# A decoder layer on one core: a new order of the small stages between attention and experts

## The edit

On PE, the third and fourth out products move up between the gate steps, the fourth ahead of the second gate step; the transposes of the first half's normed rows (`back(0, 5)`) move ahead of the sixth out product and the seventh score product; and the last score product, `qk(7)`, moves behind the first expert's products. On ACT and DVE the fourth block's `rows(3)` moves one stage up; on DVE `back(0, 5)` and `back(0, 6)` each move ahead of the `rows` call before them. The warm-up matmuls are 2, 5 and 6 in place of 3, 3 and 4, at other places.

```diff
@@ PE_AT
-         (22, 1): [("back", 0, 8), ("outs", 6), ("back", 0, 9), ("outs", 7)], (28, 1): [("back", 1, 5)],
+         (22, 1): [("qk", 7), ("back", 0, 8), ("outs", 6), ("back", 0, 9), ("outs", 7)], (28, 1): [("back", 1, 5)],
...
-WARM = (3, 3, 4)
+WARM = (2, 5, 6)
@@ tail() of ACT
                 rows(2)
                 outs(1)
                 front(1, 2)
+                rows(3)
                 front(1, 3)
-                rows(3)
                 outs(2)
                 outs(3)
@@ tail() of DVE
                 rows(2)
                 front(1, 2)
                 front(1, 3)
+                rows(3)
                 front(1, 4)
-                rows(3)
                 front(1, 5)
...
                 head(0, 0, 6)
+                back(0, 5)
                 rows(5)
-                back(0, 5)
+                back(0, 6)
                 rows(6)
-                back(0, 6)
                 back(0, 7)
@@ tail() of PE
                 of_rows(1)
                 qk(3)
+                outs(2)
+                front(1,
+                3)
+                outs(3)
+                front(1,
+                4)
                 stay_warm(WARM[0])
                 front(1,
-                3)
-                stay_warm(WARM[1])
-                front(1,
-                4)
-                outs(2)
-                front(1,
                 5)
-                outs(3)
                 ex(4)
                 qk(4)
                 ex(5)
+                stay_warm(WARM[1])
                 outs(4)
                 qk(5)
                 ex(6)
-                outs(5)
-                qk(6)
                 stay_warm(WARM[2])
                 back(0,
                 5)
+                outs(5)
+                qk(6)
                 ex(7)
-                qk(7)
                 back(0,
                 6)
```

More of the change, by code:

```diff
@@ L1545, in at @@
             def at(s, place):
-                stages = dict(front=front, of_context=of_context, of_rows=of_rows, outs=outs, back=back)
+                stages = dict(front=front, of_context=of_context, of_rows=of_rows, outs=outs, back=back, qk=qk)
                 for stage, *which in PE_AT.get((s, place), ()):
```

## The computation

```python
x = x + hyperbolic_attention(layernorm(x))          # 16 heads of 8, 8 sequences of 128 rows
x = x + mlstm(layernorm(x), ctx, ctx)               # 4 heads of 32, gates from [q, k, v]
x = x + moe(layernorm(x))                           # 8 experts of 256, top 2 of 8

# mlstm, per sequence and head
log_fg = log_sigmoid(fg);  cs = cumsum(log_fg)
log_D  = where(causal, cs_i - cs_j + ig_j, -inf)
D      = exp(log_D - max(log_D))
C      = (q @ k.T / sqrt(32)) * D
h      = (C / (maximum(abs(sum(C)), exp(-max_log_D)) + 1e-6)) @ v
out    = (h - mean(h)) * rsqrt(var(h) + 1e-6) * scale

# moe, per row
probs  = top-2 softmax(x @ router.T), renormed
y      = sum_e probs_e * (silu(x @ gate_e + b) * (x @ up_e + b)) @ down_e + probs @ down_b
```

## Where the time went without the edit

| | before |
|---|---|
| time, median of 3 runs | 247.17 us (246.69 to 248.42) |
| profiled execution: time | 249.05 us |
| profiled execution: span, granted clock | 246.5 us, 0.834 |
| PE busy, share of the span | 196.2 us, 80% |
| DVE busy | 189.1 us, 77% |
| ACT busy | 157.6 us, 64% |
| POOL busy | 112.2 us, 46% |

### One profiled run, no edit

How to read it: one execution, slowest core, us unless ns; L and a number is a source line. 1 busy time by engine, 2 the same in 40 slices (tenths; PEclk the granted TensorE clock), 3 DMA queues, 4 the chain that set the end, 5 groups by cost and what they waited for, 6 DMA issues and landing times. The chain is left out here.

```text
span 246.5 us, 6372 instructions
## 1 busy us (share of the span) xinstructions
PE 196.2 (80%) x2330; PEld 152.0 (62%) x2330; DVE 189.1 (77%) x532; ACT 157.6 (64%) x319; POOL 112.2 (46%) x151
## 2 busy tenths in 40 slices
PE   0797343668687787698899967989999998999994
PEld 0363132456465565487666535578889887898884
DVE  5889879999999999999787488382877844656554
ACT  2499969999999998876436453362555758332320
POOL 9830345694656444636960600130577556643000
PEclk9999955575959657755579996897999999999999
DMA  4304584867285069300030000000000000100001
GB/s 124 92 2 111 162 213 119 225 156 191 70 280 180 11 180 338 87 3 3 1 162 13 1 0 0 0 0 3 0 3 3 0 3 0 43 1 3 0 0 44
DMA packets 28251, 17.41 MB, mean 71 GB/s; under 512 B 11572, under 2 KB 26300, under 8 KB 27964
## 3 DMA queue, kind: packets, MB, share of 16 engines
q1 hardware_dynamic: 28220, 17.01, 24.7%
HBM read 12.03 MB, written 4.92 MB: 69 GB/s over the span
## 5 line engine op out<-in xcount | busy, mean ns | idle before, releaser
L1391 DVE SCALAR_TENSOR_TENSOR dist_mem<-P,gub,dist_mem 128x512 f32<-128x512 f32 x32 | 23.7, 749 | 25.3 <-ACT dist_mem L882 25.0
L882 ACT ACTIVATE dist_mem<-P,gub 128x512 f32<-128x512 f32 x32 | 21.8, 687 | 30.8 <-PE P L1496 30.8
L602 POOL TENSOR_SCALAR m_gt<-dist_mem 128x640 uint8<-128x640 f32 x16 | 29.2, 1824 | 6.9 <-issue 5.0
L1496 PE MATMUL P<-cf,dist 128*128 128x128 f32 x80 | 24.1, 384 | 8.1 <-ACT shift L766 8.1
L1496 PEld LDWEIGHTS PO<-proj_mem,dist_mem 128*128 128x128 f32 x244 | 29.4, 192 | 1.0
L1496 PE MATMUL PO<-proj_mem,dist_mem 128*128 128x128 f32 x244 | 30.0, 276 | 0.0
L1496 PE MATMUL P<-xhi,whi 128*128 128x512 f32 x64 | 27.2, 425 | 1.2 <-DVE dist_mem L1391 1.1
L652 POOL TENSOR_TENSOR wlo<-wgu,whi 128x512 fp32r<-128x512 f32 x16 | 20.9, 1307 | 15.1 <-DVE xn L1001 12.1
L1496 PE MATMUL P<-xlo,whi 128*128 128x512 f32 x64 | 25.7, 402 | 0.0
L1496 PE MATMUL P<-xhi,wlo 128*128 128x512 f32 x64 | 25.6, 400 | 0.0
L1496 PEld LDWEIGHTS P<-cf,dist 128*128 128x128 f32 x80 | 15.5, 194 | 13.3 <-ACT shift L766 10.4
(11 more groups left out here) (267 smaller groups left out, 516.0 us busy)
## 6 DMA issues: line engine op xcount, KB each, us to landing
q_split<-split_mem SPq DMA_DIRECT2D x16, 128.0 KB, 2.5
k_split<-split_mem SPq DMA_DIRECT2D x4, 512.0 KB, 3.6
stq<-q_split SPq DMA_DIRECT2D x16, 128.0 KB
stk<-k_split SPq DMA_DIRECT2D x16, 128.0 KB
split_mem<-no_rows SPq DMA_DIRECT2D x1, 1024.0 KB, 6.6
wgu<-gate_w SPq DMA_DIRECT2D x1, 1024.0 KB, 5.8
wgu<-up_w SPq DMA_DIRECT2D x1, 1024.0 KB, 9.8
dist<-no_rows SPq DMA_DIRECT2D x1, 1024.0 KB, 4.6
```

Of the source, the lines that this page charges most:

```text
L602: pool.tensor_scalar(m_gt[:, g.k % 2, :], e2[:, g.k % 2, :], 4.0 - ATT_EPS, None, ALU.is_gt).then_inc(sm["gt_done"], 1)
L882: A(sil[:, f, :], (P1, P2)[f][:, 0, :], ACT.Silu, bias=gub[:, 0, one:one + 1]).then_inc(sm["sil_done"], 1)
L1391: V.scalar_tensor_tensor(hT[:, z % 2 * 2 + f, :], (P1, P2)[f][:, 1, :], gub[:, 1, one:one + 1], sil[:, f, :], ALU.add, ALU.mult).then_inc( ...
L1496: return nc.tensor.matmul(out_, lhsT, rhs, start=start, stop=stop, **more)
```

## Expected

A chain over ACT, DVE and PE was taken to set the first expert's start, no engine being full. Gains of 1.5 and 0.7 us, less 0.4, plus 0.8 made 2.6 us: 244.6 us, between 242.6 and 246.4.

## Measured

Faster: a run takes 0.75% less time than it did.

The changed kernel takes 246.34 us (median of 20 runs, 243.97 to 249.00) beside 247.98 us (median of 20 runs, 246.69 to 250.99) for the kernel before: a ratio of 0.9925, 95% interval 0.9901 to 0.9949, or 1.9 us of 248. Medians here count all runs, while ratios compare only the runs in the faster of the chip's two states, so a ratio is not the quotient of its medians. The profiled execution took 246.29 us, with a span of 244.4 us at a granted clock of 0.860 (before: 246.5 us, 0.834).

The account below looks back on a forecast made before the run.

Parts of the forecast that it names:

- First term: Before the first expert: transposes ahead of the sixth out product start once DVE has normed the rows; gain 1.5 us.
- Second term: Head norm on DVE: its 0.76 us wait for ACT's copy of the fourth out product goes; gain 0.7 us.
- Third term: Router to second expert: an added score row and the moved last score product cost some 0.4 us.
- Fourth term: Second expert's products: denser PE work may avoid the low clock costing about 1.6 us; half counted, 0.8 us gain.
- such a shift survives to the end: From the second expert on PE runs without pause, so time gained before that is kept to the end.
- The strongest way to a slower kernel: Clock falls earlier, stays low through the first two experts, outweighing the 1.8 us saved: 248.5 us; slower given 0.05.

## Review

### Why the prediction was right, and where it was not

The forecast was 244.6 us, between 242.6 and 246.4, from a kernel of 247.17 us, a ratio of 0.9896; measured were 246.34 us and a ratio of 0.9925. Direction and range hold, the range by 0.06 us; 1.9 us came in place of 2.6, a gain of under 1%, where over 1% had been given the larger chance. The main cause is not the one that the forecast put first, and that the sum came near is in part luck: in the profiled execution two of its four terms were off, by 1.0 and 0.8 us in opposite directions.

Starts below are counted from the fourth block's score product, the last product ahead of the changed code. The out products and score products are the matmuls of the second stage for each block of rows.

**The main cause is where the warm-up matmuls stand.** The kernel before, with the order of all its work kept and only the warm-ups put at the new places in the new numbers, took 0.9906 of its time (0.9868 to 0.9943), as much as the whole change. The new order with the warm-ups left as they were took 0.9970 (0.9925 to 1.0015), which shows no gain, though it leaves room for half a per cent. In the kernel before, PE idled 1.82 and 1.42 us ahead of the fifth and sixth out products; then the sixth out product and the score product behind it ran at the low clock, 1.92 and 2.05 us, where full speed takes 1.1 (granted clock 0.68 between 151.0 and 159.5 us; the two levels are 1.2 and 2.4 GHz). The transposes stood behind them. With five and six warm-ups in the two idle stretches, the last four taken out and nothing else changed, the pair took 1.08 and 1.10 us and the kernel 0.9873 of its time (0.9826 to 0.9921). With the four only taken out it took 1.0018 (0.9960 to 1.0075), though its one trace starts the first expert 1.0 us sooner: what the times show is owed to the filled gaps, not to the four matmuls that stood in the way.

The Trainium skill, "TensorE: Matmul & The Clock Gate", section "What's actually happening", says that the throttled clock is the default and that activity releases it. The traces agree: after PE had idled for 1.82 and 1.42 us the next two products took 1.92 and 2.05 us, with the gaps filled 1.08 and 1.10 us.

**First term, 1.5 us for transposes as soon as the rows are normed.** With the second term the size was right (below), the reason half right. The start was as forecast: the transposes moved from 18.7 to 14.4 us, and ACT's copy of their result followed the sixth out product as computed (155.37 us; the sum gives 155.8 less the 0.7 of the second term, 155.1). The sixth out product ran at the full clock, as the sum had it (1.08 us against 1.0), and it did so with the new order and the old warm-ups too (1.08 us). The step that failed: the order was taken as the only way to this gain, without asking what the old order would give with the new warm-ups. It gives as much: with them the transposes started as the last rows were normed, and the first expert 1.6 us sooner than before. With the new order and the old warm-ups the trace shows 1.55 us as well. The two are two ways to one gain, and they do not add up: the changed kernel, which has both, starts the first expert 2.2 us sooner, second term included.

**Second term, 0.7 us for the fourth out product ahead.** The head norm's wait of 0.76 us for ACT went, and its first operation started 0.82 us sooner. Of that 0.5 us was left at the norms of the rows, since the next score row on DVE now waits 0.20 us for its score product: PE stood idle for 1.13 us, where the fourth out product had been, and ran this product at the low clock (1.92 us). First and second term together came to 2.16 us at the first expert, against 2.2 forecast.

**Third term, 0.4 us lost ahead of the second expert.** This is the term that was mis-sized: 2.16 us of gain at the first expert were 0.73 at the second, a loss of 1.43. About 0.4 of it is the score row and the score product put ahead of the router's end, as forecast: where POOL does not collide, first and second expert stand 6.95 us apart in the old order (the last four warm-ups taken out) and 7.36 in the new (POOL held back). The other 1.0 us is a collision that the forecast had not seen, 1.2 us in the changed kernel (8.55 us apart) against 0.2 in the kernel before (7.12): the first expert's end lets POOL, the GpSimd engine, prepare the fourth expert's weights, and that now falls on the router's last operations on DVE. They took 0.61 and 1.23 us where the kernel before had 0.16 and 0.65. With POOL held back until the router's weights were written, they took 0.16 and 0.19 us and the second expert started 1.2 us sooner than in the changed kernel. In the time this is not shown: 0.9908 (0.9876 to 0.9940) against 0.9925 (0.9901 to 0.9949). The trace of the new order with the old warm-ups may say why: there DVE's operation started at 160.71 and POOL's cast at 160.72 us, and DVE was not held (0.16 us); in the changed kernel POOL was first by 0.01 us. So the collision need not be there in every execution.

The Trainium skill, "SBUF — State Buffer", section "Who interferes with whom", says that a DVE instruction with two SBUF inputs contends with a GpSimd instruction that reads SBUF, and that the issue order decides which of the two blocks the other. The traces agree: DVE's two operations, each begun just behind POOL's cast or subtraction, ended within 0.05 us of its end.

**Fourth term, half of 1.6 us for the clock in the second expert.** In the profiled execution the second expert ran at full speed (0.39 us a product), and its twelve products took 2.85 us to the first down product in place of 4.42: all of the 1.6 us. But it is no fixed gain: with the last score product put back, the same warm-ups did not keep the clock there (0.63 us a product), and with the old order and the filled gaps, the lowest ratio of all, it was low for part of the second expert too. Of the four kernels with all the new warm-ups, one trace each, three ran the whole second expert at full speed and one did not; of the other four none did. So what sets the clock there is not settled, nor how often it is high. In the profiled execution it is the larger part: of the 2.30 us gained by the first down product, 0.73 were there as the second expert started and 1.57 came in its products. The new warm-ups in the old order show the same split of a larger gain (1.57 and 1.57 us).

The premise that such a shift survives to the end holds: from the first down product on, the eight traces take 75.4 to 75.5 us alike.

The strongest way to a slower kernel, a low clock that stays through two experts, did not come: the first expert ran at full speed in every trace taken.

### What to carry to other kernels

When a stretch with an idle matmul engine ends in products of double length ahead of something that others wait for, first compute the old order at the full clock, and only then what a new order adds; the two can be the same gain. Matmuls that keep the clock belong into the stretches in which the engine waits: here eleven of them in two gaps, in place of four elsewhere, took 1.3% off the kernel without touching the order of its work, while only taking out the four showed no gain. And a stage that is pulled forward also pulls what it releases: look up which engine starts on its semaphore, and on whose operands.

### What the runs showed of the hardware that was not expected

- Which of DVE and POOL started first, by about 0.01 us, went with which of them waited. In the changed kernel DVE at 160.57 behind POOL at 160.56 us took 0.61 us for 128 x 4 elements; with the new order and the old warm-ups DVE at 160.71 ahead of POOL at 160.72 us took 0.16, and POOL's cast 0.64 in place of 0.61 us.
- The same 128 x 32 product of two SBUF tensors took 0.19 us with POOL idle, 0.65 us in the kernel before (begun 0.01 us behind POOL's cast of 0.61 us), and 1.23 us behind POOL's subtraction of 1.26 us.
- DVE's reciprocal, which reads one SBUF tensor, was not held. With the last score product put back it began inside POOL's cast and took 0.18 us, as it does with POOL idle:

```profile
160.15 0.18 DVE L1375 RECIPROCAL rsum<-rsum 128x4 f32<-128x4 f32 x1
```

```profile
160.13 0.61 POOL L647 CAST whi<-wgu 128x512 fp32r<-128x512 f32 x1 [6.82 <-PE P L1496]
```

- The part ahead of the changed code, which is the same in all kernels, ended between 136.68 and 138.47 us in eight traces. A gain of one microsecond read from two traces has to be taken from a point behind that part.
